# Graph attention with self loops kept out of the sorted edges and joined to the means in the finish

## The chip, the cores and the metric

One core of a Trainium2 chip runs the whole program. The metric is the device time of one execution in microseconds, as the median of several runs; smaller is better. The engines are TensorE (PE in the rows; PEld are its weight loads), VectorE (DVE), ScalarE (ACT), GpSimd (POOL) and SyncE (SP).

## What is computed

A graph of N = 1250 nodes with 128 features and E = 21250 edges (20000 drawn ones, both ways, and one loop a node) passes four residual blocks, each behind a layer norm and a ReLU. The block that matters here is the third: five graph attention layers with two heads, each of which appends another self loop to every node, with edge features of zero:

```python
loop = jnp.arange(N, dtype=edge_index.dtype)
src = jnp.concatenate([edge_index[0], loop])
dst = jnp.concatenate([edge_index[1], loop])
edge_attr_full = jnp.concatenate([edge_attr, jnp.zeros((N, F))], axis=0)
...
edge_emb = edge_attr_full @ ew.T + eb
xw = x @ W
xj = xw[src].reshape(-1, H, D) + edge_emb.reshape(-1, H, D)
xi = xw[dst].reshape(-1, H, D)
alpha = leaky_relu(einsum(xi, att_i) + einsum(xj, att_j), 0.2)
amax = segment_max(alpha, dst)
ea = exp(alpha - amax[dst])
denom = segment_sum(ea, dst)
msg = xj * (ea / (denom[dst] + 1e-16))[..., None]
aggr = segment_sum(msg, dst)
return aggr.mean(axis=1) + b
```

The other blocks are a weighted sum over edges, a second kind of attention (dense, over a matrix of edge counts) and twelve steps of a diffusion that uses the same counts.

## The kernel before

The nodes are T = 10 tiles of 128. In the prologue the edges are sorted by destination: `edge_places` (L510) finds each edge's place, `move_edges` (L682) scatters 128 edge records at a time into `sorted_edges` by an indirect DMA of GpSimd's queue, `sorted_views` (L780) reads the sorted records back and makes the masks and one-hot rows that the layers need. Each destination tile begins a new chunk of 128 edges, so with the self loops (one column of 128 for each of the ten tiles, `UN`) there are at most `CH` = 186 chunks; arrays are laid out for `NCH` = 192. Beside this the prologue counts the pairs of nodes (`pair_places`, `pair_sums`) and computes the first two blocks. `first_gathers` (L957) already starts 36 gathers of layer 0.

`block2` (L1879) is the five layers, one after the other, each closed by a barrier. A layer is `attention` (L1338) and a finish. In `attention`:

- TensorE makes the score of every node (L1392), looks the scores up for each edge by one-hot matmuls, six chunks to a step (L1411), VectorE masks and sums them (L1495, L1502) and adds the edge terms (L1506 to L1508).
- The running maximum over the edges of a destination is a scan forwards and one backwards (L1522, L1523) with carries between chunks; the maxima are turned back by TensorE and subtracted (L1548), ScalarE takes the exponential (L1581).
- GpSimd issues one indirect DMA for each chunk (L1606): 128 rows of node features go into a slot of `ring`, which has `SLOTS` = 84. A gather waits for the one eight before it, and from slot 84 on for the chunk that used the slot (`summed`). ScalarE copies the 17 edge features (16 and a one) beside the rows, `RING` = 6 chunks at a time (L1574).
- VectorE makes a one-hot of the destination times the weight for each chunk and head (L1558), and TensorE adds the chunk's 145 columns (`STEP`: 128 features and 17) to the sums of the destination tile in PSUM (L1454).

The finish (L1909 to L2011): when all chunks are summed, VectorE reads the sum of the weights (the column of ones), takes the reciprocal, halves it for the mean over heads (L1915 to L1918), scales the edge features into `side` (L1921) and the features into `mean`, in four groups of three tiles ("trios", the last of one tile), group by group and head by head (L1928). TensorE turns each group (L1943, L1946), ScalarE copies it (L1989, L1994), TensorE multiplies it with the layer's weights (L1956, L1958), VectorE applies the floor (L1932), TensorE turns the result back (L1965), ScalarE copies it to `h` (L2000) and SyncE stores the group to `node_rows` (L2011). The order on TensorE is written out by hand. The next layer's gathers wait for these stores.

## Time and profile before

| | us |
|---|---|
| three runs, median (lowest to highest) | 2391.34 (2391.27 to 2396.25) |
| the profiled execution | 2395.3 |
| its span, first to last instruction | 2393.5 |
| PE busy | 1839.0 (77%) |
| DVE busy | 1483.6 (62%) |
| POOL busy | 1286.9 (54%) |
| ACT busy | 442.7 (18%) |

The span is what the trace covers; 1.8 us lie around it. Busy shares are means over very different stages: the prologue (to about 740 us), five layers of about 220 to 260 us, and the diffusion steps (from about 2025 us), in which TensorE is busy throughout. The views used below are the page's groups of instructions, windows (busy time of an engine in a stretch, with the clock granted to TensorE as a share of 2.4 GHz), groups by line, and timelines (instructions in order of time; in brackets the idle time of the engine before, and what ended it).

### The profile page before, as it was taken

The numbers are of one execution on the slowest core, as the hardware profiler recorded it, in microseconds if no ns is written. First come the engines' busy times: TensorE is split into PE (matmuls) and PEld (weight loads), VectorE is DVE, ScalarE is ACT, GpSimd is POOL, SyncE is SP. The second block draws the span as 40 slices with busy tenths as digits, with TensorE's granted clock in tenths as the row PEclk, the third lists the DMA queues.
The fourth block names the chain that finished last, engine by engine and source line by source line (L and its number), as shares of the span: only waits on it lengthen the run. The fifth ranks groups of instructions, "written<-read, shape, count | busy, mean of one in ns | idle before, by whom it ended". The sixth has DMA issues, their size and how long they took to land. (4 is left out here: it accounts for less than half of the span.)

```text
span 2393.5 us, 40312 instructions
## 1 busy us (share of the span) xinstructions
PE 1839.0 (77%) x11437; PEld 1296.4 (54%) x11444; DVE 1483.6 (62%) x3990; ACT 442.7 (18%) x872; POOL 1286.9 (54%) x1290
## 2 busy tenths in 40 slices
PE   6556599878856787687777777687768776999998
PEld 3243355532255685575566655575557554666665
DVE  8878688488697884885468644974378444222222
ACT  0131142467752000000010001000100002222221
POOL 2777778770056675777747774777476770000000
PEclk9999999988968898898788977897879787999999
DMA  4000000030011121222211221122124220000000
GB/s 126 2 1 1 12 8 9 9 124 29 1 36 45 47 53 40 56 54 53 53 42 52 54 54 42 52 53 54 40 54 158 53 54 11 0 0 0 0 0 11
DMA packets 56387, 92.42 MB, mean 39 GB/s; under 512 B 25917, under 2 KB 40361, under 8 KB 55498
## 3 DMA queue, kind: packets, MB, share of 16 engines
q0 software_dynamic: 40768, 63.28, 10.5%
q1 hardware_dynamic: 15498, 27.55, 3.3%
q8 instruction: 73, 1.20, 0.2%
q14 instruction: 48, 0.39, 0.1%
HBM read 75.38 MB, written 15.29 MB: 38 GB/s over the span
## 5 line engine op out<-in xcount | busy, mean ns | idle before, releaser
L1606 POOL DMA_INDIRECT arena<-node_rows,idx x894 | 852.4, 953 | 389.9 <-issue 193.5
L1454 PE MATMUL ps<-arena,scratch 128*128 128x145 f32 x3720 | 652.4, 330 | 177.4 <-issue 84.3
L1454 PEld LDWEIGHTS ps<-arena,scratch 128*128 128x128 f32 x3720 | 563.3, 214 | 268.7 <-issue 263.0
L1558 DVE TENSOR_SCALAR scratch<-lane,rec,logits 128x128 f32<-128x128 f32 x1860 | 525.3, 362 | 275.2 <-PE ps L1454 269.7
L2103 PE MATMUL ps<-arena,h_sb 128*128 128x512 f32 (+1 forms) x720 | 256.3, 514 | 0.0
L692 POOL DMA_INDIRECT sorted_edges<-rec,idx x177 | 203.5, 1150 | 56.8 <-issue 53.3
L506 POOL DMA_INDIRECT paired_edges<-attr_part,idx x167 | 175.7, 1052 | 87.9 <-issue 50.0
L2103 PEld LDWEIGHTS ps<-arena,h_sb 128*128 128x128 f32 x720 | 136.5, 191 | 115.0 <-issue 114.9
L1411 PE MATMUL ps<-scratch,arena 128*128 128x80 bf16 x2880 | 155.6, 213 | 47.0 <-DVE scratch L1495 27.5
L1411 PEld LDWEIGHTS ps<-scratch,arena 128*128 x2880 | 139.3, 105 | 63.1 <-issue 56.7
L2189 DVE TENSOR_TENSOR arena<-ps,arena 128x512 f32<-128x512 f32 (+1 forms) x36 | 21.3, 592 | 227.5 <-PE ps L2103 227.5
L758 PE MATMUL ps<-scratch 128*128 128x256 f32 x536 | 145.7, 414 | 10.3 <-DVE scratch L733 3.3
L974 POOL DMA_INDIRECT arena<-node_rows,idx x36 | 49.1, 1363 | 152.1 <-DMA node_rows<-h_sb 141.5
L758 PEld LDWEIGHTS ps<-scratch 128*128 128x128 f32 x536 | 82.9, 190 | 73.2 <-issue 65.6
L1989 ACT COPY arena<-ps 128x384 f32<-128x384 f32 (+1 forms) x40 | 17.0, 424 | 542.6 <-PE ps L1946 542.5
L1495 DVE TENSOR_TENSOR scratch<-ps,arena 128x480 f32<-128x480 f32 x160 | 99.4, 652 | 12.4 <-PE ps L1411 12.3
L1574 ACT COPY arena<-rec 128x102 f32<-128x102 f32 x155 | 37.0, 279 | 326.9 <-PE ps L1454 326.9
L1502 DVE TENSOR_REDUCE logits<-scratch 128x480 f32 x160 | 96.2, 643 | 0.0
L2146 ACT ACTIVATE arena<-ps,cols 128x512 f32<-128x512 f32 (+1 forms) x72 | 39.6, 601 | 252.3 <-PE ps L2111 252.3
L729 DVE TENSOR_TENSOR scratch<-lane,attr_part 128x512 f32<-128x512 f32 x67 | 46.4, 693 | 29.8 <-PE ps L758 25.7
L1798 DVE CUSTOM_DVE_ANT_0 h_sb<-arena 128x1280 f32<-128x1280 f32 x40 | 59.6, 1489 | 6.9 <-ACT arena L1757 3.1
L2119 PEld LDWEIGHTS ps<-arena 128*128 128x128 f32 x480 | 57.4, 192 | 5.7 <-issue 5.7
(393 smaller groups left out, 2145.9 us busy)
## 6 DMA issues: line engine op xcount, KB each, us to landing
arena<-node_rows,idx POOLq DMA_INDIRECT x930
edge_counts<-arena SPq DMA_DIRECT2D x1, 6400.0 KB, 19.7
arena<-edge_counts SPq DMA_DIRECT2D x1, 6400.0 KB, 19.8
sorted_edges<-rec,idx POOLq DMA_INDIRECT x177
paired_edges<-attr_part,idx POOLq DMA_INDIRECT x167
node_rows<-h_sb SPq DMA_DIRECT2D x12, 192.0 KB, 2.0
sorted_edges<-rec SPq DMA_DIRECT2D x1, 2112.0 KB, 11.5
rec<-sorted_edges SPq DMA_DIRECT2D x1, 2112.0 KB, 7.8
```

The lines of the kernel that those rows point to most:

```text
L506: pool.indirect_dma_start(g.pairs_d, bass.IndirectOffsetOnAxis(ap=pos[0:P, col:col + 1], axis=0), g.pair_in[0:P, col, :], None).then_inc(g ...
L692: pool.indirect_dma_start(g.sorted_d, bass.IndirectOffsetOnAxis(ap=g.idx[:, 0, col:col + 1], axis=0), g.rec[:, col, :], None).then_inc(g.g ...
L758: pe.matmul(g.ps[:, bass.ds(at, 2 * P)], hot_d[:, u, k, :], hot_ws[:, u, k].rearrange("p k e -> p (k e)"), start=False, stop=True, skip_gr ...
L1411: mm = pe.matmul(bank[4 + u][:, k * H * 2 * NB:(k + 1) * H * 2 * NB], g.onehotT[:, bass.ds(c * P, P)], scores[:, part].rearrange("p h s b ...
L1454: mm = pe.matmul(g.ps[:, bass.ds(at + hd * g.HEAD, STEP)], hot[:, c % HOTS, hd, :], ring[:, c % SLOTS, :], start=False, stop=True, skip_gr ...
L1495: dve.tensor_tensor(masked[:, u, :].rearrange("p (c h w) -> p c h w", c=CB, h=H), bank[4 + u][:, 0:WIDTH].rearrange("p (c h w) -> p c h w" ...
L1502: dve.tensor_reduce(lg[:, chunks, 0:H], masked[:, u, :].rearrange("p (c h w) -> p c h w", c=CB, h=H), AX_X, ALU.add).then_inc(q["reduced"], 1)
L1558: last = dve.tensor_scalar(hot[:, k, hd, :], g.lane[:], g.rec[:, ch, R_DLO:R_DLO + 1], lg[:, ch, hd:hd + 1], ALU.is_equal, ALU.mult)
L1606: pool.indirect_dma_start(ring[:, ch % SLOTS, 0:D], None, g.table, bass.IndirectOffsetOnAxis(ap=g.idx[:, 0, ch:ch + 1], axis=0)).then_inc( ...
L1798: dve.tensor_tensor_reduce(junk, line[:, h], mask[:, t, :], 1.0, -BIG, ALU.subtract, ALU.max, most[:, h, t:t + 1]).then_inc(q["found"], 1)
L2103: mm = pe.matmul(bank[n][:, 0:e - p], g.h[:, s_, :], C[:, s_, p:e], start=s_ == 0, stop=s_ == T - 1)
L2119: mm = pe.matmul(bank[5 + n][:, t * P - p:t * P - p + P], zT[:, k, t * P:(t + 1) * P], w2[:, k, :], start=k == 0, stop=k == 1)
```

## The change

The ten columns of self loops leave the edge arrays (`EA`, `UN`, `UC`): sort, scatter and views run over `UE` = 170 columns, `CH` becomes 176 and `NCH` 180. The loop's part of a layer is made apart. Its logit comes from ten more score matmuls and a constant term of the zero edge (`loop_term`). Each edge carries the maximum of its destination as one more column for each head (`STEP` 147), so that the finish gets that maximum back from the sums as a weighted mean. There the loop's logit is compared with it, and two exponentials rescale the sum or the loop's weight, whichever has the lower maximum. The node's own features, scaled by the loop's share, are made on ScalarE for head 0 and on GpSimd for head 1, and each mean is one multiply-add for a tile. TensorE now turns three groups of means ahead of the first multiplication. Rings become `RING` 8 and `SLOTS` 88. The forward scan no longer overwrites `h`.

```diff
-RING = 6
+RING = 8
...
-STEP = 145
+STEP = 147
...
-    USED = (EA + T * (P - 1)) // P
+    USED = (E + T * (P - 1)) // P
     CH = -(-USED // RING) * RING
     G = 2
-    GC = 96
+    GC = 90
...
-    SLOTS = 84
+    SLOTS = 88
...
-    put = list(range(g.UF + 1)) + list(range(g.UE, g.UC))
+    put = list(range(g.UF + 1))
...
-    BATCHES = NCH // (2 * B)
+    CH = g.CH
+    BATCHES = CH // (2 * B)
...
+        dve.memset(g.onehotT[:, CH * P:NCH * P], 0.0)
+        dve.memset(g.attr_part[:, CH:NCH, :], 0.0)
...
+        for k in range(L * H2):
+            mm = pe.matmul(bank[2][:, L * H2 + k:L * H2 + k + 1], ewn[:, k // H2, k % H2, NA - 1:NA].broadcast_to([P, P]),
+                           attj[:, k // H2, k % H2:k % H2 + 1], start=True, stop=True)
...
+        for t in range(T):
+            mm = pe.matmul(bank[6][:, NB * S + t * S:NB * S + (t + 1) * S], g.hT[:, t * P:(t + 1) * P], folded, start=True, stop=True)
         mm.then_inc(q["scores"], 1)
...
         pe.wait_ge(q["shifted"], 1)
+        pe.wait_ge(q["peaks"], 1)
...
+                    if c == 0:
+                        pe.wait_ge(q["peaks"], 2)
...
+            dve.tensor_copy(left[:, 0], found)
+            last = dve.tensor_copy(loops, bank[6][:, NB * S:(NB + T) * S].rearrange("p (t s) -> p t s", t=T))
...
+        c.step(dve.tensor_tensor(loop_logit, loops[:, :, 0:H], loops[:, :, H:S], ALU.add))
+        c.step(dve.tensor_tensor(loop_logit, loop_logit, loop_term.unsqueeze(1).broadcast_to([P, T, H]), ALU.add))
+        dve.scalar_tensor_tensor(loop_logit, loop_logit, 0.2, loop_logit, ALU.mult, ALU.max).then_inc(q["loops"], 1)
...
+                act.copy(ring[:, at:at + RING, D + NA:STEP], peaks[:, r * RING:(r + 1) * RING, :])
...
+        act.copy(peaks.rearrange("p c h -> p h c"), bank[4][:, 0:H * NCH].rearrange("p (h c) -> p h c", h=H)).then_inc(q["peaks"], 1)
         act.activation(lg[:, :, 0:H], lg[:, :, 0:H], ACT.Exp).then_inc(q["weights"], 1)
         if raw:
+            act.wait_ge(q["peaks"], 1)
+            act.copy(ring[:, :, D + NA:STEP], peaks[:, 0:SLOTS, :]).then_inc(q["peaks"], 1)
...
-                c.step(dve.reciprocal(den, den))
-                c.step(dve.tensor_scalar(den, den, 1.0 / H, None, ALU.mult))
+                c.step(dve.reciprocal(inv, total[:, 0]))
+                dve.wait_ge(loops, 1)
+                c.step(dve.tensor_tensor(peak, total[:, 1], inv, ALU.mult))
+                c.step(dve.tensor_tensor(peak, peak, loop_logit.rearrange("p t h -> p h t"), ALU.subtract))
+                c.step(dve.scalar_tensor_tensor(peak, total[:, 0], 1.0, peak, ALU.min, ALU.mult))
+                dve.tensor_scalar(gap[:, 0], peak, 0.0, None, ALU.min).then_inc(q["gaps"], 1)
+                dve.tensor_scalar(gap[:, 1], peak, -1.0, 0.0, ALU.mult, ALU.min).then_inc(q["gaps"], 1)
+                dve.wait_ge(q["shares"], 1)
+                c.step(dve.tensor_tensor(total[:, 1], share[:, 0], total[:, 0], ALU.mult))
+                c.step(dve.scalar_tensor_tensor(total[:, 1], total[:, 1], 1.0e-16, share[:, 1], ALU.add, ALU.add))
+                c.step(dve.reciprocal(inv, total[:, 1]))
+                dve.scalar_tensor_tensor(share[:, 1], share[:, 1], 1.0 / H, inv, ALU.mult, ALU.mult).then_inc(q["loop_share"], 1)
+                c.step(dve.scalar_tensor_tensor(share[:, 0], share[:, 0], 1.0 / H, inv, ALU.mult, ALU.mult))
...
+                dve.wait_ge(q["loop_share"], 1)
+                dve.tensor_tensor(ones, ones, share[:, 1], ALU.add).then_inc(q["sides"], 1)
                 for n, p, e in trios:
                     for hd in range(H):
-                        found = bank[n + 4 * hd][:, 0:(e - p) * STEP].rearrange("p (k w) -> p k w", w=STEP)[:, :, 0:D]
-                        dve.tensor_tensor(mean[:, p:e, hd, :], found, den[:, hd, p:e].unsqueeze(2).broadcast_to([P, e - p, D]),
-                                          ALU.mult).then_inc(q["means"], 1)
+                        dve.wait_ge(q["loop_more"] if hd else q["loop_rows"], n + 1)
+                        for t in range(p, e):
+                            last = dve.scalar_tensor_tensor(mean[:, t, hd, :], bank[n + 4 * hd][:, (t - p) * STEP:(t - p) * STEP + D],
+                                                            share[:, 0, hd, t:t + 1], own[:, hd, t, :], ALU.mult, ALU.add)
+                        last.then_inc(q["means"], 1)
...
                 turn_means(1)
+                turn_means(2)
                 multiply(0)
-                turn_means(2)
+                turn_means(3)
                 multiply(1)
-                turn_means(3)
                 turn_back(0)
...
+            @block.gpsimd
+            def _(pool):
+                pool.wait_ge(q["loop_share"], 1)
+                for n, p, e in trios:
+                    pool.tensor_tensor(own[:, 1, p:e, :], g.h[:, p:e, :], share[:, 1, 1, p:e].unsqueeze(2).broadcast_to([P, e - p, D]),
+                                       ALU.mult).then_inc(q["loop_more"], 1)
...
+                act.wait_ge(q["gaps"], 2)
+                act.activation(share, gap, ACT.Exp).then_inc(q["shares"], 1)
+                act.wait_ge(q["loop_share"], 1)
+                for n, p, e in trios:
+                    for t in range(p, e):
+                        scaled = act.activation(own[:, 0, t, :], g.h[:, t, :], ACT.Copy, scale=share[:, 1, 0, t:t + 1])
+                    scaled.then_inc(q["loop_rows"], 1)
...
-            c.step(dve.tensor_scalar(rdeg, g.degs[:], -1.0, None, ALU.add))
-            c.step(dve.tensor_scalar(rdeg, rdeg, 1.0, None, ALU.max))
+            c.step(dve.tensor_scalar(rdeg, g.degs[:], 1.0, None, ALU.max))
```

The lines of the changed kernel are numbered anew. On GpSimd, from the gathers of layer 0 to those of layer 1, before (the gathers are L1606):

```order
L1606 DMA arena<-node_rows,idx 128x128 x150
L1898 UNCONDITIONAL_BRANCH
L90 ISA
L1598 UNCONDITIONAL_BRANCH
L1606 DMA arena<-node_rows,idx 128x128 x186
```

and in the changed kernel (the gathers are L1624, the multiplications by the loop's share L2025):

```order
L1624 DMA arena<-node_rows,idx 128x128 x140
L2021 UNCONDITIONAL_BRANCH
L2025 TENSOR_TENSOR arena<-h_sb,arena 128x384 x3
L2025 TENSOR_TENSOR arena<-h_sb,arena 128x128
L1916 UNCONDITIONAL_BRANCH
L90 ISA
L1616 UNCONDITIONAL_BRANCH
L1624 DMA arena<-node_rows,idx 128x128 x176
```

Each layer has ten gathers less, and four multiplications stand between its last gather and the barrier. On VectorE, in the finish, from the reciprocal to the first means (L1928), before:

```order
L1917 RECIPROCAL arena<-arena 128x20
L1918 TENSOR_SCALAR arena<-arena 128x20
L1921 TENSOR_TENSOR arena<-ps,arena 128x9x17
L1921 TENSOR_TENSOR arena<-ps,arena 128x17
L1921 TENSOR_TENSOR arena<-ps,arena 128x9x17
L1921 TENSOR_TENSOR arena<-ps,arena 128x17
L1928 TENSOR_TENSOR arena<-ps,arena 128x3x128 x6
L1928 TENSOR_TENSOR arena<-ps,arena 128x128 x2
```

and in the changed kernel from the first reciprocal to the two shares (L1951, L1952); ScalarE's exponential lies between L1946 and L1948, and the scaling of the edge features, the ones column and twenty multiply-adds (L1966) follow:

```order
L1940 RECIPROCAL arena<-arena 128x20
L1942 TENSOR_TENSOR arena<-arena 128x20
L1943 TENSOR_TENSOR arena<-arena,scratch 128x20
L1944 SCALAR_TENSOR_TENSOR arena<-arena 128x20
L1945 TENSOR_SCALAR arena<-arena 128x20
L1946 TENSOR_SCALAR arena<-arena 128x20
L1948 TENSOR_TENSOR arena<-arena 128x20
L1949 SCALAR_TENSOR_TENSOR arena<-arena 128x20
L1950 RECIPROCAL arena<-arena 128x20
L1951 SCALAR_TENSOR_TENSOR arena<-arena 128x20
L1952 SCALAR_TENSOR_TENSOR arena<-arena 128x20
```

Ten small steps now stand where one scaling (L1918) stood. On TensorE, in the finish, around the first multiplication (L1956 before, L1995 now; L1943 and L1982 turn the means, L1946 and L1985 the edge features), before:

```order
L1943 MATMUL ps<-ident,arena 128x128 x3
L1946 MATMUL ps<-ident,arena 35x128
L1956 MATMUL ps<-arena,w2x 128x384 x2
L1958 MATMUL ps<-arena,ew 128x384
L1943 MATMUL ps<-ident,arena 128x128 x3
L1946 MATMUL ps<-ident,arena 35x128
L1943 MATMUL ps<-ident,arena 128x128 x3
L1946 MATMUL ps<-ident,arena 35x128
```

and in the changed kernel:

```order
L1982 MATMUL ps<-ident,arena 128x128 x3
L1985 MATMUL ps<-ident,arena 35x128
L1982 MATMUL ps<-ident,arena 128x128 x3
L1985 MATMUL ps<-ident,arena 35x128
L1982 MATMUL ps<-ident,arena 128x128 x3
L1985 MATMUL ps<-ident,arena 35x128
L1995 MATMUL ps<-arena,w2x 128x384 x2
L1997 MATMUL ps<-arena,ew 128x384
L1982 MATMUL ps<-ident,arena 128x128
L1985 MATMUL ps<-ident,arena 35x128 x3
L1982 MATMUL ps<-ident,arena 128x128
```

The third group's two turns moved from behind the first multiplication to ahead of it, and the last group's from behind the second to behind the first.

## Rows read from the trace of the kernel before

**Rows 1.** The page, costliest groups: two gather lines of GpSimd.

```profile
L1606 POOL DMA_INDIRECT arena<-node_rows,idx x894 | 852.4, 953 | 389.9 <-issue 193.5
...
L974 POOL DMA_INDIRECT arena<-node_rows,idx x36 | 49.1, 1363 | 152.1 <-DMA node_rows<-h_sb 141.5
```

**Rows 2.** Windows over the gathers (L1606) of layers 0, 1 and 4: GpSimd busy (instructions), clock, DMA.

```profile
742.10:937.20 195.10, 143.44 (x150) 0.88 0.20 51
961.10:1194.60 233.50, 177.04 (x186) 0.83 0.21 53
...
1737.80:1977.50 239.70, 177.24 (x186) 0.83 0.26 79
```

**Rows 3.** Timeline, TensorE, layer 0: start, duration, line, count [idle before <-releaser].

```profile
741.73 4.44 PE L1392 MATMUL ps<-scratch,hT 128*64 128x4 f32 x80 [8.66 <-DVE scratch L1465]
...
784.56 1.89 PE L1411 MATMUL ps<-scratch,arena 128*128 128x80 bf16 x36 [0.38 <-DVE scratch L1495]
...
806.85 12.92 PE L1454 MATMUL ps<-arena,scratch 128*128 128x145 f32 x96
...
900.12 0.76 PE L1454 MATMUL ps<-arena,scratch 128*128 128x145 f32 x4 [0.35 <-DVE scratch L1558]
```

**Rows 4.** Timeline, all engines, end of layer 1 to start of layer 2.

```profile
1193.63 0.94 POOL L1606 DMA_INDIRECT arena<-node_rows,idx  x1 [0.30 <-issue]
...
1197.59 1.33 PE L1454 MATMUL ps<-arena,scratch 128*128 128x145 f32 x4 [1.77 <-issue]
...
1199.04 0.28 DVE L1915 TENSOR_SCALAR arena<-ps 128x1 f32<-128x1 f32 x3
1199.36 0.28 DVE L1917 RECIPROCAL arena<-arena 128x20 f32<-128x20 f32 x1
1199.67 0.18 DVE L1918 TENSOR_SCALAR arena<-arena 128x20 f32<-128x20 f32 x1
...
1200.51 3.27 DVE L1928 TENSOR_TENSOR arena<-ps,arena 128x384 f32<-128x384 f32 x8
...
1201.20 0.87 PE L1943 MATMUL ps<-ident,arena 128*128 128x128 f32 x3 [2.28 <-DVE arena L1928]
...
1209.11 1.53 PE L1956 MATMUL ps<-arena,w2x 128*128 128x384 f32 x4 [0.91 <-ACT arena L1994]
...
1212.99 1.53 PE L1956 MATMUL ps<-arena,w2x 128*128 128x384 f32 x4 [0.37 <-ACT arena L1994]
...
1220.26 0.94 POOL L1606 DMA_INDIRECT arena<-node_rows,idx  x1 [25.68 <-DMA node_rows<-h_sb]
```

**Rows 5.** Timeline, GpSimd, layer 0: the gather for chunk 84.

```profile
808.78 0.94 POOL L1606 DMA_INDIRECT arena<-node_rows,idx  x1 [6.45 <-PE ps L1454]
```

**Rows 6.** Groups by line, ScalarE, 1200 to 1240 us: small copies and an activation.

```profile
L1574 ACT COPY arena<-rec 128x102 f32<-128x102 f32 x14 | 2.6, 276 | 0.0
...
L1576 ACT ACTIVATE scratch<-ones 128x1 f32<-128x1 f32 x1 | 0.2, 202 | 1.7 <-PEq L91 1.7
```

**Rows 7.** Groups by line, VectorE, 166 to 231 us.

```profile
L604 DVE SCALAR_TENSOR_TENSOR arena<-ps,arena,lower 128x128 bf16<-128x128 f32 x180 | 51.6, 347 | 10.4 <-PE ps L657 10.4
```

**Rows 8.** Groups by line and form, GpSimd: a fill.

```profile
L345 POOL MEMSET rec<- 128x4224 f32 x1 | 3.6, 3610 | 0.0
```

**Rows 9.** Windows, all engines, the finish of layer 1; the number after POOL is the clock.

```profile
1195.00:1204.50 9.50, 5.39 (x24) 4.67 (x24) 4.70 (x19) 1.73 (x6) 0.00 (x0) 0.64 0.03 9
1204.50:1219.00 14.50, 11.58 (x50) 6.27 (x48) 2.20 (x4) 4.52 (x18) 0.00 (x0) 1.00 0.11 35
```

**Rows 10.** Timeline, GpSimd, start of layer 0: its first gather there.

```profile
742.17 0.94 POOL L1606 DMA_INDIRECT arena<-node_rows,idx  x1 [7.04 <-POOLq L91]
```

**Rows 11.** Timeline, VectorE and GpSimd, end of the prologue.

```profile
676.66 8.21 DVE L844 TENSOR_TENSOR arena<-nodeid,scratch 128x7680 bf16<-128x7680 f16 x1
...
677.94 7.74 POOL L974 DMA_INDIRECT arena<-node_rows,idx  x1 [0.30 <-issue]
```

**Rows 12.** Timeline, VectorE, start of the pair sums.

```profile
279.86 0.69 DVE L729 TENSOR_TENSOR scratch<-lane,attr_part 128x512 f32<-128x512 f32 x1 [4.16 <-DMA attr_part<-paired_edges]
```

More of the change, by code:

```diff
@@ L340, in _ @@
         pool.memset(g.w_in[:, UF:UE], 0.0)
-        pool.memset(g.attr_in[:, UF:UE, :], 0.0)
-        for side in range(2):
-            last = pool.iota(g.ends_i[:, side, UE:UC], [[P, UN]], base=0, channel_multiplier=1)
-        last.then_inc(g.s_self, 1)
+        pool.memset(g.attr_in[:, UF:UE, :], 0.0).then_inc(g.s_ready, 1)
         pool.memset(g.rec[:], 0.0).then_inc(g.s_zero, 1)
@@ L579, in _ @@
         for t in range(T):
-            last = dve.tensor_tensor_scan(cum[:, :, t], g.ones[:, 0:1].broadcast_to([P, UC]), cnt[:, :, t],
+            last = dve.tensor_tensor_scan(cum[:, :, t], g.ones[:, 0:1].broadcast_to([P, UE]), cnt[:, :, t],
                                           0.0, ALU.mult, ALU.add)
@@ L643, in _ @@
         pe.wait_ge(s_ev, 2 + 2 * PAIRS)
-        pe.matmul(bank[0][:, 0:T], g.upper[:], cum[:, UC - 1, :], start=True, stop=True)
-        pe.matmul(bank[1][:, 0:T], g.ones[:], cum[:, UC - 1, :], start=True, stop=True).then_inc(s_look, 1)
+        pe.matmul(bank[0][:, 0:T], g.upper[:], cum[:, UE - 1, :], start=True, stop=True)
+        pe.matmul(bank[1][:, 0:T], g.ones[:], cum[:, UE - 1, :], start=True, stop=True).then_inc(s_look, 1)
         pe.sem_inc(s_rank, 2)
@@ L665, in _ @@
         act.wait_ge(g.pairs_done, UE // B)
-        act.wait_ge(g.s_self, 1)
+        act.wait_ge(g.s_ready, 1)
         for u in range(2):
@@ L1335, in message_tiles, with attention @@
         yield slice(full, g.T), last[:, :, :, lo:hi], [1, rest]
-def attention(g, block, name, H, F, weights_, bias, logit_terms, ahead=0, last_layer=False):
+def attention(g, block, name, H, F, weights_, bias, logit_terms, loop_term, ahead=0, last_layer=False):
     nc, T, D, CH, NCH, G, GC = g.nc, g.T, g.D, g.CH, g.NCH, g.G, g.GC
@@ L1375, in attention @@
     ends = lot.take([P, 2, G, H])
+    loops, loop_logit = lot.take([P, T, S]), lot.take([P, T, H])
+    peaks = masked.rearrange("p u w -> p (u w)")[:, 0:NCH * H].rearrange("p (c h) -> p c h", h=H)
     rowbuf = lot.take([4, 4, NCH])
@@ L1471, in _ @@
         else:
-            last = dve.tensor_copy(left[:, 0], found)
+            dve.tensor_copy(left[:, 0], found)
+            last = dve.tensor_copy(loops, bank[6][:, NB * S:(NB + T) * S].rearrange("p (t s) -> p t s", t=T))
         c.step(last)
@@ L1607, in _ @@
                                     bass.IndirectOffsetOnAxis(ap=g.idx[:, 0, ch:ch + 1], axis=0)).then_inc(got[ch % LANES], 16)
-    return q["summed"]
+    return q["summed"], q["loops"], loop_logit
 def block1(g, block, hT_in):
@@ L1898, in block2 @@
         with nc.Block(name=f"b2_{l}") as block:
-            summed = attention(g, block, f"b2_{l}", H, F, w_l, None, g.attr_part[:, :, l * H:(l + 1) * H], 0 if l else g.ahead, l == L - 1)
-            names = ("dve", "means", "sides", "turned", "rows_copied", "side_copied", "out", "hT", "h_turned", "h")
+            summed, loops, loop_logit = attention(g, block, f"b2_{l}", H, F, w_l, None, g.attr_part[:, :, l * H:(l + 1) * H],
+                                                  g.loop_term[:, l * H:(l + 1) * H], 0 if l else g.ahead, l == L - 1)
+            names = ("dve", "gaps", "shares", "loop_share", "loop_rows", "loop_more", "means", "sides", "turned", "rows_copied", "side_copied", "out", "hT", "h_turned", "h")
             q = {n: g.sem(f"b2_finish_{n}") for n in names}
             lot = Lot(g.deep)
-            den = lot.take([P, H, T])
+            total, gap, share = lot.take([P, 2, H, T]), lot.take([P, 2, H, T]), lot.take([P, 2, H, T])
+            inv, peak = lot.take([P, H, T]), lot.take([P, H, T])
             mean = lot.take([P, T, H, D])
+            own = lot.take([P, H, T, D])
             side = lot.take([P, T, AT])
@@ L1913, in _ @@
                 for hd in range(H):
[L1914 to L1915 removed]
+                    for k, at in enumerate((D + NA - 1, D + NA + hd)):
+                        for ts, sums, (b, w) in message_tiles(g, hd * g.HEAD, at, at + 1):
+                            last = dve.tensor_scalar(total[:, k, hd, ts].rearrange("p (b w) -> p b w", b=b).unsqueeze(3), sums,
+                                                     0.0 if k else 1.0e-30, None, ALU.add)
```

99 lines of the change are left out of this document (49 added, 50 removed).

## The prediction

> **What bounds the kernel now.** I read the page first, then the gathers of the five attention layers one by one, then the timeline from the end of one layer to the start of the next. In the page GpSimd's row gather is the costliest group: 894 gathers, 953 ns each, and half of the idle time ahead of them (193.5 of 389.9 us) is no wait for another engine but issue [rows 1]. Layer by layer [rows 2]: layer 0 still has 150 gathers to issue (36 went out ahead) and takes 195.1 us for them; layer 1 issues 186 in 233.5 us, 1.255 us each, and layers 2 and 3 are alike; layer 4 takes 239.7 us. TensorE doesn't need that long: in layer 0 it ran the first 154 chunks between 806.85 and 900.12 us, 0.606 us a chunk, and only then fell to the gathers' pace [rows 3]. In layers 1 to 4 the messages begin some 63 us after the first gather, so at that pace 186 chunks would be done after 63 + 113 = 176 us, 57 us before the last gather. So a layer is GpSimd's gathers, end to end, then a tail of about 2.7 to 4.3 us until the last chunk is multiplied, then the finish, and nothing of the next layer's gathers runs under it: the last gather of layer 1 starts at 1193.63, the last message matmul ends at 1198.92, and the first gather of layer 2 starts at 1220.26, after 25.68 us in which GpSimd waited for the store of the new node rows [rows 4]. That chain is what the change is priced on. The chain of waits itself reaches back only through the last block, where nothing much changes.
>
> **The gathers removed.** Self loops make 10 of the 186 chunks of a layer. Layers 1 to 4 issue 176 gathers instead of 186: 4 x 10 x 1.255 = **-50.2 us**, if GpSimd stays the bound. It does: 176 chunks take 220.9 us of gathers, and TensorE would have to need over (220.9 - 63) / 176 = 0.90 us a chunk to be later, against 0.606. Its moving rows grow from 145 to 147 columns, 1.4% of that. Gathers are the one thing here that has no cover, so their price is taken whole.
>
> Layer 0: ten gathers less are 10 x 1.25 = -12.5 us. It has a stall besides: with 84 slots GpSimd waits 6.45 us for the first chunk to be summed before it refills slot 0 [rows 5]. With 88 slots it gets there four gathers (5.0 us) later. The messages begin about 0.6 us earlier: the look-up loses one double step of 2.27 us (180 chunks instead of 192, six to a step), the ten more score matmuls cost 20 records at 4.44 / 80 us = 1.1 us [rows 3], the copy of their 40 columns 0.2 us, the copy of the maxima on ScalarE ahead of the exponential some 0.5 us (the zeroing of the banks now waits for it). So about 0.85 us of the stall is left, 5.6 less. Layer 0: **-18.1 us**, between -16 (the stall's release comes late) and -20.
>
> In layers 1 to 4 these steps ahead of the messages have no price: 57 us of slack lie over them, and if that were gone they would come to some 1 us a layer. The same holds for ScalarE's copies of attributes and maxima into the ring, eight chunks at a time, and for the three loop-logit steps on VectorE, which fall into its wait for the transposes.
>
> **The finish.** Now, from the end of the messages (1198.92): four reads of the sums, a reciprocal of 0.28 and a scaling of 0.18 us with 0.03 between dependent steps, then the sides; the first mean is ready after 2.1 us and the transposes start at 1201.20, 2.28 us in [rows 4]. The change puts more on this path, all of it in a row. Four reads more, at three in 0.28: +0.28. The scaling goes: -0.21. Three small steps (the maximum, its difference, the gate) at 0.21: +0.63; two clamped gaps +0.25; ScalarE's exponential of 40 columns 0.2 (its smallest activation takes 0.20 [rows 6]) and the hand-over 0.06: +0.26; two small steps, a reciprocal and the share, 0.21 + 0.21 + 0.31 + 0.21, and the second share behind it: +1.01; the self loop's share added to the ones column: +0.21. Then the first mean is three instructions of 128 columns in place of one of 384. For one of those the low end is 0.16 us (eight means, 2560 columns, in 3.27 us [rows 4]) and the high end 0.29 (a like form from PSUM with a scalar per lane, 180 in 51.6 us [rows 7]); taken at 0.24, three are 0.72 for 0.55: +0.17. Sum **+2.6 us** before the first transpose, with ends +2.4 and +2.8.
>
> What the multiplied rows of the node itself need lies beside that. ScalarE makes head 0's ten scaled rows from 3.1 us on; at 14 copies in 2.6 us [rows 6] a group of three takes 0.6, and VectorE asks for the first at 4.1 us. GpSimd makes head 1's, three of 384 columns and one of 128. No row shows a multiplication there. The nearest rows are, below, a fill of 4224 columns in 3.61 us (0.85 ns a column, 0.33 us for 384) [rows 8] and, above, the gather's 0.94 us [rows 4]. I take 0.94, since a multiplication reads two inputs where the fill only writes. Then the groups are ready at 4.1, 5.0 and 6.0 us, and VectorE asks for them at about 4.8, 6.2 and 7.6: hidden, and hidden up to some 1.45 us each. The Trainium skill, GPSIMD Engine Reference, section on performance versus the Vector engine, gives 4497 ns for an addition of 2048 columns; my estimate by it is 0.84 us for 384, and the sum would be the same.
>
> Turning three groups ahead gives some of it back. Now TensorE turns the third group after the first multiplication, and the second multiplication then waits 0.91 us for ScalarE's copies, the third 0.37 us [rows 4]. With the third group's two turns ahead, both waits have their copies done: -1.28 us. The turns themselves move and are not added; they run on the higher clock now, and would still: the clock stood at 0.64 in the mean, near the lower level of 1.2 GHz, while TensorE waited and made the first four turns, and at 1.00, the level of 2.4 GHz, from 1204.5 on, 3.3 us after the first turn [rows 9], which is about where the fifth turn will start. VectorE delivers a mean group each 0.7 us, faster than the 0.85 us of a turn on the lower clock. Net per finish +2.6 - 1.28 = +1.3, and 0.1 for hand-overs: **+1.4**, ends +0.5 (all steps at their low ends) and +2.6 (nothing given back). Five finishes, each on the path: **+7.0 us**.
>
> **The rest.** The prologue ends when GpSimd is through its 36 early gathers, not when VectorE is: 7.04 us pass between its last one and layer 0's first [rows 10]. Those gathers are slowed by VectorE: one took 7.74 us beside the 8.21 us block mask [rows 11]. The mask shrinks by 12 of 192 chunks (-0.5), and the 48 passes behind it become 44: the 36 gathers took 49.1 us [rows 1], less 36 x 0.94 and the 6.8 of that one this is 8.5 us in 48 passes, 0.18 a pass (-0.7). Upstream, VectorE waits 4.16 us for the paired edges [rows 12], whose 167 puts stay; so the 10 shorter sort columns, the ten sorted puts removed and the ten small weight matmuls added all lie under that wait or are over long before the sorted records are read. I take -0.6 for the paired puts, which VectorE disturbs less: prologue **-1.8**, ends -5 and +1. The last block loses one small step of 0.2 us: **-0.2**.
>
> **Sum.** -50.2 - 18.1 + 7.0 - 1.8 - 0.2 = **-63.3 us**. The profiled execution took 2395.3 us (span 2393.5 and 1.8 around it), so 2332.0; it lies 4.0 above the median of the runs, 2391.3, so the forecast is **2328 us**, 2.7% less. About 0.2% (4.8 us) is what a measurement of this kernel can tell from no change.
>
> **The rivals.** *The shared port.* The gather of 7.74 us began beside a VectorE instruction with two inputs in SBUF and ended after it, so the two engines can shut each other out. The two share steps and the addition to the ones column have two such inputs, and GpSimd's multiplications start just then. If the addition only gets through behind all four, it starts at 3.1 + 3 x 0.94 + 0.3 = 6.2 instead of 3.9 us: +2.3 per finish, +11.7 in all, **2340**. Against it: a gap between two of them would let it in after at most 0.94. The Trainium skill, SBUF — State Buffer, section "Who interferes with whom", states this rule: a VectorE instruction with two SBUF inputs contends with a GpSimd one that reads SBUF, and the first holds the port for its whole instruction. The row of the gather agrees as far as it goes.
>
> *The clock.* TensorE waits 4.9 us instead of 2.3 before the turns. If the higher clock then comes only after the first multiplication, two turns cost 0.3 more each and that multiplication up to 1.2: +1.8 per finish, **2337**.
>
> *Slower than before: GpSimd's multiplications bound the finish.* The third group's turn now stands ahead of the first multiplication, and so waits for three of them. Past 1.45 us each, every further us costs 3 per finish. To eat 63.3 us in five finishes takes 12.7 us each, so 5.7 us for 384 columns, 15 ns a column, six times the gather and seventeen times the fill: then **2391 or more**. Nothing shown comes near it, but nothing shown multiplies.
>
> *The gathers don't fall.* The instruction order has 140 and four times 176, so this is nearly excluded; then +5 to +25, since only the finish would be left.
>
> **How the numbers follow.** Forecast 0.77, its own range 2318 to 2340 (the ends of the finish, -4.5 and +6; of the prologue, -3 and +3; of layer 0, 2 either way); port 0.11; clock 0.08; slower by GpSimd 0.03; gathers unchanged 0.01. To 2347 the range takes in the port and the clock with the forecast's spread on top. All three first cases are over 0.2% faster: 0.96. Within 0.2% I leave 0.01, slower 0.03.
>
> **What would show it.** Right: 176 gathers in about 221 us in layer 1; GpSimd's stall in layer 0 under 2 us; from the last message matmul to the first transpose 4.9 us, and to the next layer's first gather about 1.4 more than now; no wait of the second multiplication for ScalarE. Wrong: gathers of more than 1.3 us, messages that end well after the last gather, VectorE's mean steps waiting for GpSimd, or a finish longer by over 3 us.

## The result, and the profile after

| | before | changed | ratio, 95% interval |
|---|---|---|---|
| median of the runs, us (lowest to highest) | 2393.8 (2391.27 to 2400.17) | 2334.32 (2330.65 to 2340.93) | 0.9747 (0.9734 to 0.976) |

The change makes the kernel 2.5% faster, some 60 us; the forecast was 2.7% and 2328 us. The first profile of the changed kernel is of its longest run (2340.93 us, span 2339.2). A second one, of the first experiment below, is of a run of 2336.78 us, nearer to the median; stages are compared with that one where they differ, and it is then called the second profile.

The page of the changed kernel, costliest groups, GpSimd's two gather lines (against [rows 1]):

```profile
L1624 POOL DMA_INDIRECT arena<-node_rows,idx x844 | 807.8, 957 | 339.9 <-issue 191.7
...
L972 POOL DMA_INDIRECT arena<-node_rows,idx x36 | 46.9, 1302 | 195.3 <-DMA node_rows<-h_sb 184.6
```

Fifty gathers are gone and one costs as much as before, 957 ns against 953. The windows over the gathers of the five layers, columns as in [rows 2], second profile of the changed kernel:

```profile
738.90:919.50 180.60, 134.15 (x140) 0.87 0.20 52
944.30:1166.40 222.10, 168.64 (x176) 0.83 0.21 53
1192.10:1414.10 222.00, 168.55 (x176) 0.85 0.21 53
1442.00:1664.20 222.20, 168.72 (x176) 0.83 0.21 53
1690.20:1918.10 227.90, 168.20 (x176) 0.85 0.27 80
```

Layer 0 went from 195.1 to 180.6 us, layer 1 from 233.5 to 222.1, layer 4 from 239.7 to 227.9. The last message is multiplied 2.6 to 4.1 us after a layer's last gather, as before: GpSimd is still the bound.

TensorE at the start of layer 0, and GpSimd where it comes round to slot 0 (timelines, columns as in [rows 3]), changed kernel, first profile:

```profile
743.22 4.43 PE L1396 MATMUL ps<-scratch,hT 128*64 128x4 f32 x80 [9.83 <-DVE scratch L1474]
747.58 4.43 PE L1399 MATMUL ps<-scratch,hT 128*128 128x4 f32 x20
755.37 5.05 PE L1417 MATMUL ps<-scratch,arena 128*128 128x80 bf16 x72 [3.35 <-DVE scratch L1487]
...
807.83 3.57 PE L1445 MATMUL ps<-zerob 128*128 128x512 bf16 x8 [1.48 <-ACT scratch L1596]
811.20 1.13 PE L1463 MATMUL ps<-arena,scratch 128*128 128x147 f32 x4
```

```profile
807.82 0.94 POOL L1624 DMA_INDIRECT arena<-node_rows,idx  x1 [0.30 <-issue]
813.08 0.95 POOL L1624 DMA_INDIRECT arena<-node_rows,idx  x1 [4.32 <-PE ps L1463]
```

The ten score matmuls (L1399, 20 records) take 4.43 us, as long as the other 80 records, where the forecast had 1.1. The messages start 67.5 us after layer 0's first gather, 2.9 later than before, and GpSimd's wait for slot 0 only falls from 6.45 [rows 5] to 4.32 us.

The end of layer 1 in the changed kernel, all engines, first profile (against [rows 4]):

```profile
1175.22 0.76 PE L1463 MATMUL ps<-arena,scratch 128*128 128x147 f32 x4 [0.61 <-issue]
...
1177.74 0.17 DVE L1946 TENSOR_SCALAR arena<-arena 128x20 f32<-128x20 f32 x1
1177.94 0.24 ACT L2031 ACTIVATE arena<-arena 128x40 f32<-128x40 f32 x1 [112.18 <-DVE arena L1946]
1178.21 0.18 DVE L1948 TENSOR_TENSOR arena<-arena 128x20 f32<-128x20 f32 x1 [0.30 <-ACT arena L2031]
...
1179.16 3.03 ACT L2035 ACTIVATE arena<-h_sb,arena 128x128 f32<-128x128 f32 x10 [0.98 <-DVE arena L1951]
1179.21 2.79 POOL L2025 TENSOR_TENSOR arena<-h_sb,arena 128x384 f32<-128x384 f32 x4 [5.89 <-DVE arena L1951]
...
1179.99 0.20 DVE L1961 TENSOR_TENSOR arena<-arena 128x20 f32<-128x20 f32 x1
1180.18 5.26 DVE L1966 SCALAR_TENSOR_TENSOR arena<-ps,arena 128x128 f32<-128x128 f32 x20
...
1181.19 0.87 PE L1982 MATMUL ps<-ident,arena 128*128 128x128 f32 x3 [5.21 <-DVE arena L1966]
...
1185.47 1.46 PE L1995 MATMUL ps<-arena,w2x 128*128 128x384 f32 x4
...
1188.41 1.46 PE L1995 MATMUL ps<-arena,w2x 128*128 128x384 f32 x4
...
1191.02 1.46 PE L1995 MATMUL ps<-arena,w2x 128*128 128x384 f32 x4
...
1198.21 0.98 POOL L1624 DMA_INDIRECT arena<-node_rows,idx  x1 [16.21 <-DMA node_rows<-h_sb]
```

The first transpose comes 5.2 us after the last message (2.28 before). The three multiplications (L1995) wait for nothing. GpSimd's four multiplications are over at 1182.0, and VectorE's twenty multiply-adds run without a break beside them.

### The profile page after: what moved, and what is told of

It reads as the page before. It is cut to its first block and busy times, and to the rows that moved or that the text cites. A ratio compares the mean times of both kernels' runs of the same rounds, so it can differ in the third digit from the quotient of the medians.

```text
span 2339.2 us, 39096 instructions
## 1 busy us (share of the span) xinstructions
PE 1819.5 (78%) x11116; PEld 1281.9 (55%) x11116; DVE 1449.9 (62%) x3986; ACT 455.2 (19%) x933; POOL 1221.5 (52%) x1248
## 5 line engine op out<-in xcount | busy, mean ns | idle before, releaser
L1624 POOL DMA_INDIRECT arena<-node_rows,idx x844 | 807.8, 957 | 339.9 <-issue 191.7
L1463 PE MATMUL ps<-arena,scratch 128*128 128x147 f32 x3520 | 616.4, 328 | 140.5 <-issue 88.1
L1463 PEld LDWEIGHTS ps<-arena,scratch 128*128 128x128 f32 x3520 | 531.0, 212 | 228.2 <-issue 223.3
L1571 DVE TENSOR_SCALAR scratch<-lane,rec,logits 128x128 f32<-128x128 f32 x1760 | 493.2, 363 | 236.5 <-PE ps L1463 230.1
L686 POOL DMA_INDIRECT sorted_edges<-rec,idx x167 | 172.2, 1031 | 50.9 <-issue 50.9
L1417 PE MATMUL ps<-scratch,arena 128*128 128x80 bf16 x2700 | 150.4, 213 | 41.0 <-DVE scratch L1505 23.7
L1417 PEld LDWEIGHTS ps<-scratch,arena 128*128 x2700 | 132.8, 105 | 58.4 <-issue 50.0
L972 POOL DMA_INDIRECT arena<-node_rows,idx x36 | 46.9, 1302 | 195.3 <-DMA node_rows<-h_sb 184.6
L1505 DVE TENSOR_TENSOR scratch<-ps,arena 128x480 f32<-128x480 f32 x150 | 95.0, 652 | 12.9 <-PE ps L1417 12.4
L1512 DVE TENSOR_REDUCE logits<-scratch 128x480 f32 x150 | 90.1, 642 | 0.0
```

The lines of the kernel that those rows point to most:

```text
L686: pool.indirect_dma_start(g.sorted_d, bass.IndirectOffsetOnAxis(ap=g.idx[:, 0, col:col + 1], axis=0), g.rec[:, col, :], None).then_inc(g.g ...
L1417: mm = pe.matmul(bank[4 + u][:, k * H * 2 * NB:(k + 1) * H * 2 * NB], g.onehotT[:, bass.ds(c * P, P)], scores[:, part].rearrange("p h s b ...
L1463: mm = pe.matmul(g.ps[:, bass.ds(at + hd * g.HEAD, STEP)], hot[:, c % HOTS, hd, :], ring[:, c % SLOTS, :], start=False, stop=True, skip_gr ...
L1505: dve.tensor_tensor(masked[:, u, :].rearrange("p (c h w) -> p c h w", c=CB, h=H), bank[4 + u][:, 0:WIDTH].rearrange("p (c h w) -> p c h w" ...
L1512: dve.tensor_reduce(lg[:, chunks, 0:H], masked[:, u, :].rearrange("p (c h w) -> p c h w", c=CB, h=H), AX_X, ALU.add).then_inc(q["reduced"], 1)
L1571: last = dve.tensor_scalar(hot[:, k, hd, :], g.lane[:], g.rec[:, ch, R_DLO:R_DLO + 1], lg[:, ch, hd:hd + 1], ALU.is_equal, ALU.mult)
```

## The experiments

Two series, five rounds each, with the kernel before beside them (medians 2395.79 and 2399.3 us). "Finish" below is the time from the end of a layer's last message to the end of its last copy to `h`; its mean over the five layers is 19.26 us before, 20.46 in the second profile of the change and 20.40 in the first.

**The changed kernel again**, no edit.

> The changed kernel once more, as the control of the three kernels beside it. Theory A (the prologue's 1.5 us more, against 1.8 us less forecast, belongs to one execution in which TensorE's clock was granted at 0.92 in block 0's sums instead of 1.00): layer 0's first gather comes at 739 to 742 us instead of 743.7, and the median stays near 2333. Theory B (the change itself lengthens the prologue): again 743 to 745. Both: layer 0 has a gather stall of about 4 us at chunk 88, the 20 records of the ten new score matmuls take 4.4 us there.

2335.83 us, ratio 0.9746 (0.9732 to 0.9759). Against the profile of before: the first gather of layer 0 at 738.95 instead of 742.17 (-3.2); the five gather stretches from first to last start -14.5, -11.4, -11.5, -12.0 and -11.8; the five finishes +0.9, +1.8, +1.1, +1.3 and +0.9. The first profile had its first gather at 743.65; there the sums of the first block had the clock at 0.92, 0.98 here and 1.00 before (window 432 to 475 us in all three). Over the eight profiles of kernels with the changed prologue that first gather lies at 739.9 in the mean, 2.0 earlier than in the two with the old one (742.17 and 741.64).

**The loops' scores copied.** The ten score matmuls go; the same scores are copied from those made for the look-up.

```diff
-        for t in range(T):
-            mm = pe.matmul(bank[6][:, NB * S + t * S:NB * S + (t + 1) * S], g.hT[:, t * P:(t + 1) * P], folded, start=True, stop=True)
...
-            last = dve.tensor_copy(loops, bank[6][:, NB * S:(NB + T) * S].rearrange("p (t s) -> p t s", t=T))
+            pairs = bank[6][:, 0:NB * S].rearrange("p (t u s) -> p t u s", u=2, s=S)
+            for u, on in enumerate((slice(0, HALF), slice(HALF, P))):
+                last = dve.tensor_copy(loops[on], pairs[on, :, u, :])
```

> The ten score matmuls for the self loops go; VectorE copies the same numbers from the rows that the 40 matmuls of 64 rows already made, in two copies instead of one. Theory A (the score matmuls are on layer 0's path through the slot stall, and under cover in layers 1 to 4): the look-up of layer 0 starts 4.3 us earlier, the stall at chunk 88 falls from 4.0 to under 0.5 us, and the kernel is 3.5 to 4.5 us faster than the changed kernel, all of it in layer 0. Theory B (each layer pays for them): 5 x 2 to 4.4 us, 10 to 22 us faster. Theory C (the gathers hide them in layer 0 as well): no difference.

2330.68 us, ratio 0.9725 (0.9711 to 0.9738), some 5 us less than the change; its slowest run (2331.75) is below the fastest of the change in this series (2333.35). Its timeline of TensorE, start of layer 0:

```profile
738.80 4.44 PE L1396 MATMUL ps<-scratch,hT 128*64 128x4 f32 x80 [9.11 <-DVE scratch L1472]
747.14 4.58 PE L1415 MATMUL ps<-scratch,arena 128*128 128x80 bf16 x72 [3.90 <-DVE scratch L1487]
```

The look-up (L1415 here) starts 8.34 us after the scores, instead of 12.15 in the change; in the kernel before it was 8.06. That is 3.8 us less, with 4.3 expected, since VectorE's steps in between take 0.5 us longer with two copies. The messages start 5.0 us earlier, GpSimd's wait for slot 0 is gone, and the gathers of layer 0 take 176.1 us from the first start to the last, instead of 179.6. These 3.5 us are the part of the 5 that is shown; the rest is not explained. Layers 1 to 4 (220.9, 220.1, 220.8, 226.7) don't move by more than 0.9: there these matmuls are covered, as forecast.

**Ninety-six slots.**

```diff
-    SLOTS = 88
+    SLOTS = 96
```

> The ring has 96 slots instead of 88, nothing else. Theory A (layer 0 loses 4 us because GpSimd runs into a slot that is not free): the stall is gone, layer 0 ends 4 us earlier, layers 1 to 4 are unchanged, 3.5 to 4.5 us faster than the changed kernel. Theory B (what stops GpSimd there is something else than the slots): the pause stays at the same time and the kernel is as fast as the changed one.

2330.57 us, ratio 0.9725 (0.9712 to 0.9739). The messages of layer 0 start as late as in the change (67.5 us after the first gather), but GpSimd comes to slot 0 eight gathers later and doesn't wait; the stretch is 175.8 us. So the score matmuls cost time through the stall alone.

**Both.** The edits of the last two together.

> Copied scores and 96 slots together. Theory A (both remove the same 4 us stall): as fast as either alone within 1 us, 3.5 to 5 us faster than the changed kernel, no pause of GpSimd in layer 0 and the messages of layer 0 4.3 us earlier without use. Theory B (they cost separately): the two gains add up, 7 to 9 us.

2329.47 us (2326.35 to 2331.21), ratio 0.972 (0.9706 to 0.9733), layer 0 at 176.1 us. The two don't add up: each removes the same 4 us of waiting. It is the fastest of the kernels that compute the whole, though by only 1 us over either edit alone, which is within the spread of the runs; all three beat the change.

**No join.** The finish of before in the changed kernel, with three groups still turned ahead; the self loops are left out of the sums.

```diff
-                c.step(dve.tensor_tensor(peak, total[:, 1], inv, ALU.mult))
...
-                        for t in range(p, e):
-                            last = dve.scalar_tensor_tensor(mean[:, t, hd, :], bank[n + 4 * hd][:, (t - p) * STEP:(t - p) * STEP + D],
-                                                            share[:, 0, hd, t:t + 1], own[:, hd, t, :], ALU.mult, ALU.add)
+                        dve.tensor_tensor(mean[:, p:e, hd, :], found, den[:, hd, p:e].unsqueeze(2).broadcast_to([P, e - p, D]),
+                                          ALU.mult).then_inc(q["means"], 1)
...
-                    pool.tensor_tensor(own[:, 1, p:e, :], g.h[:, p:e, :], share[:, 1, 1, p:e].unsqueeze(2).broadcast_to([P, e - p, D]),
-                                       ALU.mult).then_inc(q["loop_more"], 1)
```

> The changed kernel with the finish arithmetic of the kernel before: it leaves the self loops out of the result altogether (the maxima are still carried and the loop logits made). Three groups are still turned ahead. Theory A (the joining costs what stands ahead of the first transpose, 5.2 us instead of 2.3): each finish is 2.5 to 3.0 us shorter, the kernel 12 to 15 us faster than the changed one. Theory B (TensorE's turns and multiplications set the finish, and VectorE's chain is partly under them): each finish 0.5 to 1.5 us shorter, 2 to 8 us faster. Either way layers 1 to 4 still take 220 us of gathers each.

2320.22 us, ratio 0.9673 (0.966 to 0.9687). The join costs 0.73% or 17 us; the five finishes are 2.7, 2.6, 4.0, 4.1 and 2.9 us shorter than in the second profile of the change, 16.3 together, above the 12 to 15 expected. The first transpose is 2.29 us after the last message again. The two layers with 4.0 and 4.1 hold the clock as well: with the join all six turns ahead of the first multiplication ran on the lower clock there (0.85 us for three matmuls), without it the last two of the six ran at 0.49 in one of them, and the first two at 0.52 and 0.49 in the other.

**Three groups ahead in the kernel before.**

```diff
                 turn_means(1)
+                turn_means(2)
                 multiply(0)
-                turn_means(2)
+                turn_means(3)
                 multiply(1)
-                turn_means(3)
                 turn_back(0)
```

> The kernel before with only TensorE's order changed: three groups turned ahead. Theory A: each finish 1.0 to 1.6 us shorter (the waits of 0.91 and 0.37 us go), the kernel 5 to 8 us faster than before. Theory B: 1.7 to 2.5 us a finish, 8.5 to 12 us. Theory C (the turned group only delays the first multiplication by as much): no difference.

2386.96 us, ratio 0.9946 (0.9932 to 0.9959): 13 us from this one move by the ratio (10 to 16 by its interval). The finishes are 17.2 us in the mean, 2.0 less than before, 10.2 in all. TensorE in the finish of layer 1, same columns:

```profile
1200.70 0.87 PE L1943 MATMUL ps<-ident,arena 128*128 128x128 f32 x3 [2.29 <-DVE arena L1928]
...
1205.00 0.84 PE L1943 MATMUL ps<-ident,arena 128*128 128x128 f32 x3
...
1205.85 1.70 PE L1956 MATMUL ps<-arena,w2x 128*128 128x384 f32 x4
...
1209.04 1.46 PE L1956 MATMUL ps<-arena,w2x 128*128 128x384 f32 x4
...
1211.64 1.46 PE L1956 MATMUL ps<-arena,w2x 128*128 128x384 f32 x4
```

The two waits of [rows 4], 0.91 and 0.37 us, are gone. The rest of the gain is in other things: a multiplication that follows a wait takes 1.53 us and one that follows work 1.46 (the second and third here); the kernel before had a wait of about 0.25 us ahead of the first multiplication in layers 0 and 4 too. In layers 2 and 3 its first multiplication began on the lower level of the clock (0.50, 1.2 GHz, in the mean from 1458.5 to 1463.2 us) and took 2.34 us, where it takes 1.46 here. Layer 2, first the kernel before, then this one:

```profile
1462.18 2.34 PE L1956 MATMUL ps<-arena,w2x 128*128 128x384 f32 x4
```

```profile
1462.90 1.46 PE L1956 MATMUL ps<-arena,w2x 128*128 128x384 f32 x4
```

So some 0.9 us of the gain in each of these two layers is the clock's, and may not come again. Against that stands that the third group's two turns can now fall on the lower clock, 0.84 us instead of some 0.52 each. In this layer both did, and the gain is 0.9 us; in the other four, in which one or more of the six turns ran at some 0.5 us, it is 1.8 to 3.0.

With the last experiment this isolates the rest of the change: neither has the join and both turn three groups ahead, so from one to the other only the edges, the layouts, the carried maxima and the loops' scores differ. The gather stretches differ by 15.0, 13.0, 12.5, 12.5 and 12.9 us, 65.9 in all; between the kernel before and the second profile of the change it was 61.1, so single profiles leave some 5 us open here. The windows of the two over layers 0 and 1, three ahead before first, no join second:

```profile
741.60:936.90 195.30, 143.89 (x150) 0.90 0.20 51
960.30:1194.90 234.60, 178.10 (x186) 0.85 0.20 53
```

```profile
736.90:917.20 180.30, 133.75 (x140) 0.87 0.20 52
939.60:1161.30 221.70, 168.20 (x176) 0.83 0.21 53
```

**Two groups ahead in the changed kernel**, the same edit backwards.

> The changed kernel with TensorE's order of before: two groups of means turned ahead, the third after the first multiplication. Theory A (turning three ahead removes the waits of the second and third multiplication, 0.9 and 0.4 us): each finish is 1.0 to 1.6 us longer, the kernel 5 to 8 us slower than the changed one. Theory B (it removes more, because the waits were longer on some layers): 1.7 to 2.5 us a finish, 8.5 to 12 us slower. Theory C (the order does nothing once the means come later): no difference.

2342.61 us, ratio 0.9763 (0.9749 to 0.9776). The finishes take 22.2 us in the mean, 1.7 more than in the second profile of the change (8.6 for five); by the ratios it is 4 us, less than that, with intervals that overlap. TensorE in its layer 1:

```profile
1187.14 1.53 PE L1995 MATMUL ps<-arena,w2x 128*128 128x384 f32 x4 [0.91 <-ACT arena L2048]
...
1191.02 1.53 PE L1995 MATMUL ps<-arena,w2x 128*128 128x384 f32 x4 [0.37 <-ACT arena L2048]
```

The two waits of before are back to the hundredth, and they are all that the forecast gave this part.

**GpSimd's multiplications three times.** Two more of each group, into an array that nothing reads.

```diff
                 for n, p, e in trios:
+                    for u in range(2):
+                        pool.tensor_tensor(extra[:, u, p:e, :], g.h[:, p:e, :], share[:, 1, 1, p:e].unsqueeze(2).broadcast_to([P, e - p, D]), ALU.mult)
                     pool.tensor_tensor(own[:, 1, p:e, :], g.h[:, p:e, :], share[:, 1, 1, p:e].unsqueeze(2).broadcast_to([P, e - p, D]),
```

> Each multiplication of GpSimd in the finish is issued three times, the first two into an array that nobody reads; the result is the same. In the changed kernel one takes 0.84 us for 384 columns and VectorE never waits for it. Theory A (cover up to about 1.45 us a group, beyond it 3 us for each us more): 2.5 us a group, each finish 2.5 to 3.5 us longer, the kernel 12 to 17 us slower than the changed one, and VectorE's means wait for GpSimd. Theory B (GpSimd's multiplications block VectorE's instructions with two inputs in SBUF by the shared port): besides, the addition to the ones column takes 0.8 us or more instead of 0.2, and the kernel is more than 20 us slower. Theory C (the cover is larger): no difference.

2348.8 us, ratio 0.9786 (0.9773 to 0.9799): some 10 us more than the change by the ratios, and 11 by the finishes (+2.4, +1.4, +1.4, +1.7, +4.2), a little under what was expected. The 4.2 of layer 4 hold the clock as well: its first multiplication ran on the lower level (0.50 in the mean from 1937.1 to 1945 us) and took 2.77 us, 1.46 in the change. VectorE and GpSimd in its layer 1:

```profile
1179.87 0.20 DVE L1962 TENSOR_TENSOR arena<-arena 128x20 f32<-128x20 f32 x1
1180.06 0.87 DVE L1967 SCALAR_TENSOR_TENSOR arena<-ps,arena 128x128 f32<-128x128 f32 x3
1181.56 1.64 DVE L1967 SCALAR_TENSOR_TENSOR arena<-ps,arena 128x128 f32<-128x128 f32 x6 [0.64 <-POOL arena L2028]
1183.92 1.64 DVE L1967 SCALAR_TENSOR_TENSOR arena<-ps,arena 128x128 f32<-128x128 f32 x6 [0.71 <-POOL arena L2028]
1186.27 1.43 DVE L1967 SCALAR_TENSOR_TENSOR arena<-ps,arena 128x128 f32<-128x128 f32 x5 [0.71 <-POOL arena L2028]
```

```profile
1179.08 1.66 POOL L2027 TENSOR_TENSOR arena<-h_sb,arena 128x384 f32<-128x384 f32 x2 [5.87 <-DVE arena L1952]
1180.70 0.82 POOL L2028 TENSOR_TENSOR arena<-h_sb,arena 128x384 f32<-128x384 f32 x1
1181.49 1.60 POOL L2027 TENSOR_TENSOR arena<-h_sb,arena 128x384 f32<-128x384 f32 x2
1183.07 0.82 POOL L2028 TENSOR_TENSOR arena<-h_sb,arena 128x384 f32<-128x384 f32 x1
```

At 2.4 us a group GpSimd sets the pace, and VectorE waits 0.64 to 0.71 us for each. At the 0.82 us of one group it doesn't. The addition to the ones column (L1962) starts at 1179.87, when GpSimd's first multiplication is ending (at 1179.91) and the second starts (1179.87), and takes 0.20 us as in the change.

## Why the prediction was right, and which terms were not

The second profile against that of before, stage by stage:

| term | forecast, us | measured, us |
|---|---|---|
| gathers of layers 1 to 4 | -50.2 | -46.7 |
| layer 0 | -18.1 | -14.5 |
| five finishes | +7.0 | +6.0 |
| prologue | -1.8 | -3.2 (mean of eight profiles -2.0) |
| the rest (last blocks, last gather to last message, stores) | -0.2 | -0.1 |
| sum | -63.3 | -58.5 |

**The gathers removed.** Right in kind: GpSimd stayed the bound, 40 gathers less in layers 1 to 4. The term is 3.5 us too large. A gather that nothing disturbs starts 1.249 us after the one before it; what a stretch takes beyond that was 1.4 to 2.0 us in layers 1 to 3 before and 2.4 to 2.5 in the second profile of the change, most of it between 50 and 100 us after the first gather. It doesn't shrink with the number of gathers, and it varies: with the edges of before and three groups ahead it was 2.0 to 2.5, and against that one the ten gathers were worth 12.5 to 13.0 us a layer. So the forecast's 1.255 a gather was near enough, and a change of the layer's own excess was not in the sum. In most layers 0.45 to 0.7 us of that excess is one gather beside a scan of VectorE (last section); why the rest grew stays open.

**Layer 0: the step that failed** is "the ten more score matmuls cost 20 records at 4.44 / 80 us = 1.1 us". They cost 4.43. The price came from a row of another shape: those 80 records have weights of 128 x 64, these have 128 x 128, at 0.22 us a record against 0.055. So the messages began 2.9 us later instead of 0.6 earlier (the forecast's own terms give 0.5), the four further slots (5.0 us) took only 2.1 us off the stall instead of 5.6, and layer 0 gave 14.5 instead of 18.1. The forecast's sign of a stall under 2 us failed with it: it is 4.3. Two experiments that share nothing, no such matmuls and more slots, take 3.5 and 3.8 us out of the layer, and both together 3.4.

**The finish.** The chain ahead of the first transpose was forecast at +2.6 us and measured +2.94 (5.22 against 2.28) in all five layers; the four further reads, the steps of 0.21 us and the exponential were as priced. The excess lies behind them: from the edge features' scaling to the first mean 0.93 us instead of 0.63 (forecast +0.21), and from there to the transpose 1.01 instead of 0.69 (forecast +0.17), since three instructions of 128 columns take 0.87 us and not 0.72. The turn order was forecast at -1.28 from the two waits. It gives -2.0 in the kernel before and -1.7 here. Net +1.2 a layer against +1.4: two errors of 0.3 to 0.7 us that cancel in part. GpSimd's multiplication was priced at 0.94 us a group, by the gather's row for want of a better one; it takes 0.82 to 0.87, and was hidden as forecast. The Trainium skill, GPSIMD Engine Reference, section on performance versus the Vector engine, had led to an estimate of 0.84, which this trace bears out (2.79 us for 1280 columns).

**The rivals.** *Shared port*: its price, a wait behind all four of GpSimd's multiplications, didn't come. The addition starts 0.03 us after the step ahead of it in every finish, with one multiplication a group and with three. Whether a single multiplication would hold it stays open: in every finish traced it starts just when the first is ending and the second starts. GpSimd in the changed kernel, layer 1, first profile, window from 1180.1 us, so without the first multiplication (the addition is at 1179.99 too):

```profile
1179.99 2.01 POOL L2025 TENSOR_TENSOR arena<-h_sb,arena 128x384 f32<-128x384 f32 x3
```

The Trainium skill, SBUF — State Buffer, section "Who interferes with whom", has the two contend, since the addition has two inputs in SBUF and the multiplication reads SBUF. These runs neither bear that out nor refute it for this pair. What held the gather of [rows 11] wasn't tried, but the scans in the last section point the same way as that row. *Clock*: came in part. In layer 1 of the first profile the clock was 0.64 in the mean from 1175 to 1184.5 us and 1.00 after, as in [rows 9]. But in three of the five finishes of either profile the third group's turns fell on the lower level, and in the second profile the start of the first multiplication too (1.51 to 1.79 us instead of 1.46). Those three finishes took 20.76 to 21.05 us against 19.84 in the other two, so up to 1.2 us more where the rival had 1.8 in each. The forecast, made on layer 1, had these turns on the higher level; layers 2 and 3 of the kernel before were already late (19.75 us against 18.94). *GpSimd as the bound*: it is there, at the place the forecast named, from somewhere between some 0.84 us a group, which is hidden, and 2.4, which is not; the forecast's point of 1.45 wasn't tried. *The gathers don't fall*: 844 instead of 894.

The prologue's gain is of the size forecast, but partly by luck. The 36 early gathers took 59.7 and 60.1 us from the first start to the last end with the old prologue and 56.4 to 57.5 in the eight profiles with the new, more than the 1.2 forecast for the mask and the passes. The wait behind them fell from 7.04 to 6.22 us, which the forecast didn't have. The 0.6 for the paired puts is not seen: the early gathers start at 676.6 us in the mean of the eight, and at 675.4 and 674.5 in the two with the old one. Single profiles scatter over 737 to 744 us for layer 0's first gather; the first profile of the change lost 1.5 us there where the second gained 3.2. In the first the 60 matmuls of the first block's sums (L1246) took 24.8 us, 21.7 in the second, which is most of the difference; what made the clock differ stays open.

## What to carry to other kernels

Price a new matmul by a row with the same shape of weights: with four moving columns the weight load is the whole cost here, and a load went up fourfold from half an array's width to the full one (the narrow ones run two at a time). Where an engine waits for a ring to come round, look at what the ring's depth is worth before shortening the work ahead of it; here eight slots bought the same 4 us as removing ten matmuls. And work taken out of the one engine without cover comes back almost whole, even when it buys a chain of small dependent steps elsewhere: 61 to 66 us of gathers here against some 16 us of join.

## What the runs showed of the hardware

- A float32 matmul of four moving columns costs its weight load: 4.35 us for 80 loads of 128 x 64 and 4.34 us for 20 loads of 128 x 128 at the start of layer 0, both at a clock of 0.50 (1.2 GHz). The single records tell where the factor of four comes from: the narrow loads come in pairs, one for each half of the results, that start 6 ns apart, a pair each 0.107 us; a full load comes alone, one each 0.213 us. The same timeline for the weight loads:

```profile
743.22 4.35 PEld L1396 LDWEIGHTS ps<-scratch,hT 128*64 128x64 f32 x80 [10.21 <-DVE scratch L1474]
747.58 4.34 PEld L1399 LDWEIGHTS ps<-scratch,hT 128*128 128x128 f32 x20
```

- GpSimd multiplies 384 columns by a broadcast share in 0.82 to 0.87 us.
- A gather can take longer beside a VectorE step with both inputs in SBUF. Each layer has two scans forwards (one input in SBUF, one in PSUM) and two backwards (both in SBUF), all of one size and 1.22 us long. In the ten profiles no gather that ran beside a forward scan alone took over 1.01 us; of the 200 beside a backward one 42 took 1.39 to 1.65 us instead of 0.94. No experiment changed a scan, so the cause is argued from this contrast and not shown. VectorE and GpSimd in layer 1, second profile of the change:

```profile
999.06 1.22 DVE L1535 TENSOR_TENSOR_SCAN scratch<-reset,ps 90x512 f32<-90x512 bf16 x1
999.38 0.94 POOL L1624 DMA_INDIRECT arena<-node_rows,idx  x1 [0.30 <-issue]
1000.31 1.22 DVE L1536 TENSOR_TENSOR_SCAN hT<-reset,scratch 90x512 f32<-90x512 bf16 x1
1000.63 1.65 POOL L1624 DMA_INDIRECT arena<-node_rows,idx  x1 [0.30 <-issue]
```

- The rise of the clock in a finish comes at no fixed step. In the five finishes of the second profile it came in the fourth turn twice and only in the first multiplication, after six turns, three times, so equal finishes differ by up to 1.2 us (19.84 to 21.05).
